# Local attention layers: stage order, ScalarE clamp, and the row maximum subtracted in PSUM by TensorE

**Trace summary.** The page is one execution under the profiler, slowest core; times in us unless marked ns, Lnnn a source line. Parts: engine busy times, 40 slices in busy tenths (PEclk is TensorE's granted clock), DMA queues, the critical chain, the costliest instruction groups (busy, mean ns, idle before and its releaser), DMA issues. The chain is left out here.

```text
span 566.6 us, 14080 instructions; the slowest of 8 cores (561.7 to 566.6 us)
## 1 busy us (share of the span) xinstructions
PE 492.5 (87%) x5048; PEld 356.3 (63%) x5048; DVE 460.6 (81%) x968; ACT 413.7 (73%) x844; POOL 268.9 (47%) x225
## 2 busy tenths in 40 slices
PE   0668599999855999999998968999999999999983
PEld 0433244444334778787787756878877887788762
DVE  5659378988097999999996978999999999889652
ACT  3842378778715788788887886878887898889753
POOL 5051111000068656755665487576567656665500
PEclk9975679999967999999999999999999999999997
DMA  5069611000003224222353103622234402521210
GB/s 140 1 118 271 240 38 38 3 1 1 2 1 87 67 72 115 75 59 60 108 158 110 39 19 96 192 75 67 57 104 141 126 22 56 156 74 48 55 51 10
DMA packets 24292, 44.67 MB, mean 79 GB/s; under 512 B 4896, under 2 KB 9264, under 8 KB 23840
## 3 DMA queue, kind: packets, MB, share of 16 engines
q1 hardware_dynamic: 22672, 41.89, 25.8%
q0 software_dynamic: 688, 1.41, 1.7%
q10 hardware_dynamic: 864, 0.47, 0.4%
HBM read 19.50 MB, written 0.13 MB: 35 GB/s over the span
## 5 line engine op out<-in xcount | busy, mean ns | idle before, releaser
L816 POOL TENSOR_TENSOR rotn<-rot,rnorm 128x512 f32<-128x512 f32 x82 | 84.8, 1044 | 81.7 <-ACT rnorm L1042 69.7
L466 DVE TENSOR_REDUCE part<-ps_s 128x2 f32<-128x1024 f32 x64 | 77.0, 1223 | 21.1 <-PE ps_s L558 20.0
L510 ACT ACTIVATE prob<-ps_e 128x512 f32<-128x512 f32 x128 | 69.6, 597 | 21.2 <-PE ps_e L582 19.4
L812 POOL TENSOR_TENSOR rot<-rot 128x512 f32<-128x512 f32 x42 | 53.5, 1275 | 43.0 <-DVE rot L882 43.0
L1014 ACT ACTIVATE kT<-turns 64x512 f32<-64x512 f32 x84 | 49.5, 589 | 9.5 <-PE turns L1121 8.3
L1121 PE MATMUL turns<-ident,rotn 128*128 128x128 f32 x328 | 47.6, 278 | 6.1 <-POOL rotn L816 3.6
L799 POOL TENSOR_TENSOR tab<-rope_sb,scales 128x256 f32<-128x256 f32 x21 | 19.4, 926 | 69.0 <-POOLq L395 62.9
L582 PE MATMUL ps_e<-qs,ks 32*128 32x256 f32 x256 | 46.5, 367 | 6.5 <-ACT prob L510 6.5
L1132 PE MATMUL qvp<-w_hi,x_hi 128*128 128x512 f32 x82 | 40.4, 493 | 13.3 <-issue 7.0
L582 PEld LDWEIGHTS ps_e<-qs,ks 32*128 32x128 f32 x256 | 29.0, 203 | 35.7 <-ACT prob L510 19.3
L807 POOL TENSOR_TENSOR rot<-rot 128x512 f32<-128x512 f32 x40 | 50.2, 1276 | 0.0
(11 more groups left out here) (159 smaller groups left out, 1243.7 us busy)
## 6 DMA issues: line engine op xcount, KB each, us to landing
vwin<-vtile SPq DMA_DIRECT2D x120, 128.0 KB, 2.4
w_raw<-in_lqkv SPq DMA_DIRECT2D x18, 512.0 KB, 4.0
vwin<-vtile SPq DMA_DIRECT2D x80, 64.0 KB, 2.0
wo_sb<-in_lwo SPq DMA_DIRECT2D x6, 512.0 KB, 4.9
w_sb<-in_lw SPq DMA_DIRECT2D x6, 384.0 KB, 5.4
ks<-w_hi SPq DMA_DIRECT2D x8, 256.0 KB, 8.0
w_sb<-in_lw SPq DMA_DIRECT2D x6, 192.0 KB, 5.4
xin<-in_x_all SPq DMA_DIRECT2D x4, 256.0 KB, 8.2
```

The lines of the kernel that those rows point to most:

```text
L466: dve.tensor_reduce(part[:, d % 2, t, :, c:c + 1], ps_s[:, SSLOT["scores", u] % SRING], AX.X, ALU.max).then_inc(v_max, 1)
L510: act.activation(prob[:, i % PSLOTS], ps_e[:, ESLOT["exp", i] % ERING], ACT.Exp, scale=GD ** -0.5).then_inc(a_exp, 1)
L812: pool.tensor_tensor(rot[:, 1, HEADS[h]], rot[:, 1, HEADS[h]], rot2[:, 1, HEADS[h]], ALU.add).then_inc(g_addk[h], 1)
L816: pool.tensor_tensor(rotn[:, part, HEADS[h]], rot[:, part, HEADS[h]], rnorm[:, part, HEADS[h]].unsqueeze(2).broadcast_to([P, PAIRS, HD]), ...
```

**Timings so far.**

| | before |
|---|---|
| median of 3 runs | 570.88 us |
| the profiled execution's own time | 568.34 us |
| its span, slowest core (others 561.7 to 563.6, one 566.3) | 566.6 us |
| PE matmul busy | 492.5 us, 87% |
| PE weight load busy | 356.3 us, 63% |
| DVE busy | 460.6 us, 81% |
| ACT busy | 413.7 us, 73% |
| POOL (GpSimd) busy | 268.9 us, 47% |
| granted TensorE clock, mean of the slowest core | 0.944 |

**Computes.**

```python
DIM, DEPTH, HEADS, DIM_HEAD, WINDOW, INNER = 128, 6, 16, 64, 32, 1024
def l2norm(t):
    return t / jnp.maximum(jnp.linalg.norm(t, axis=-1, keepdims=True), 1e-12)
def attn_layer(x, Wqkv, qs, ksc, Wo):
    q, k, v = heads(jnp.split(x @ Wqkv, 3, -1))
    q = l2norm(q) * qs                       # then rotary tables, the same for k
    k = l2norm(k) * ksc
    ...
    # each window of 32 queries looks at 64 keys: its own window and the one before
    sim = jnp.einsum('bhwie,bhwje->bhwij', bq, bk2) * QK_SCALE
    sim = jnp.where(mask, -jnp.finfo(sim.dtype).max, sim)
    attn = jax.nn.softmax(sim, -1)
    out = jnp.einsum('bhwij,bhwje->bhwie', attn, bv2)
    return out.transpose(0, 2, 1, 3).reshape(b, n, INNER) @ Wo
for i in range(DEPTH):
    x = attn_layer(shift_tokens(x), Wqkv[i], q_scale[i], k_scale[i], Wo[i]) + x
    x = ffn_layer(shift_tokens(x), ln_g[i], ln_b[i], W1[i], b1[i], W2[i], b2[i]) + x
```

**Patch.**

- DVE's `clamp_q` and `clamp_k` (the maximum of the sum of squares with 1e-24) go. ACT's `norms_q` and `norms_k` wait for the sums themselves and clamp with a Relu with bias -1e-24, and the Ln after it has bias 1e-24: one more ACT instruction of 128x16 in each.
- DVE's `less_max` goes. `maxima` writes the negated maximum as fp32r, and a new PE stage `subtract_max` adds it to the scores where they are in PSUM: one matmul of 512 columns per half, identity times the broadcast negated maximum.
- ACT's `exponentials` reads PSUM and writes SBUF, where it read and wrote SBUF. `keys` of the next step now waits for the exponential (`a_exp`), not for the subtraction.
- The lists of stages of all four compute engines have a new order, with other lags.

```diff
...
@@ -829,9 +831,9 @@
                 need(pool, p_tk[h], kv(n - 1))
                 normalize(1, h, g_mulk[h])
 
-            run(((normalize_k, 1, 2, kv), (split_share, None, 1, kv), (add_q, 1, 1, at), (add_q, 0, 1, at),
-                 (normalize_q, 0, 1, at), (normalize_q, 1, 1, at), (add_k, 0, 1, kv), (normalize_k, 0, 1, kv),
-                 (table, None, 0, kv), (add_k, 1, 1, kv)))
+            run(((add_q, 0, 1, at), (normalize_q, 0, 1, at), (add_k, 0, 1, kv), (normalize_q, 1, 1, at),
+                 (normalize_k, 0, 1, kv), (add_k, 1, 1, kv), (normalize_k, 1, 1, kv), (table, None, 0, kv),
+                 (split_share, None, 1, kv), (add_q, 1, 0, at)))
 
         @block.vector
         def _(dve):
...
@@ -898,6 +903,7 @@
 
             def sum_q(n, h):
                 dve.wait_ge(a_sqq[h], at(n))
+                need(dve, a_clq, at(n - 1))
                 dve.tensor_reduce(ssum[:, 0, HEADS[h]], sq[:, 0, HEADS[h]], AX.X, ALU.add).then_inc(v_ssq[h], 1)
                 if (n, h) == (0, 0):
 
@@ -906,31 +912,14 @@
 
             def sum_k(n, h):
                 dve.wait_ge(a_sqk[h], kv(n))
+                need(dve, a_clk, kv(n - 1))
                 dve.tensor_reduce(ssum[:, 1, HEADS[h]], sq[:, 1, HEADS[h]], AX.X, ALU.add).then_inc(v_ssk[h], 1)
-
-            def clamp_q(n):
-                for h in BOTH:
-                    dve.wait_ge(v_ssq[h], at(n))
-                need(dve, a_lnq, at(n - 1))
-                dve.tensor_scalar(clamped[:, 0], ssum[:, 0], 1e-24, None, ALU.max).then_inc(v_clq, 1)
-
-            def clamp_k(n):
-                for h in BOTH:
-                    dve.wait_ge(v_ssk[h], kv(n))
-                need(dve, a_lnk, kv(n - 1))
-                dve.tensor_scalar(clamped[:, 1], ssum[:, 1], 1e-24, None, ALU.max).then_inc(v_clk, 1)
 
             def maxima(n, h):
                 dve.wait_ge(p_s[h], at(n))
-                dve.tensor_reduce(mx[:, HEADS[h]], ks[:, h, :].rearrange("p (h k) -> p h k", k=KEYS), AX.X,
-                                  ALU.max).then_inc(v_max[h], 1)
-
-            def less_max(n, h):
-                dve.wait_ge(v_max[h], at(n))
-                need(dve, p_pt[h], at(n - 1))
-                dve.tensor_tensor(prob[:, HEADS[h]], ks[:, h, :].rearrange("p (h k) -> p h k", k=KEYS),
-                                  mx[:, HEADS[h]].unsqueeze(2).broadcast_to([P, PAIRS, KEYS]),
-                                  ALU.subtract).then_inc(v_sub[h], 1)
+                need(dve, p_less[h], at(n - 1))
+                dve.tensor_reduce(less[:, HEADS[h]], ks[:, h, :].rearrange("p (h k) -> p h k", k=KEYS), AX.X,
+                                  ALU.max, negate=True).then_inc(v_max[h], 1)
 
             def denominators(n, h):
                 dve.wait_ge(a_exp[h], at(n))
@@ -1000,13 +989,12 @@
                     last = dve.tensor_tensor(XS[HIGH, c + P:c + P + 1], edge[HIGH], YS[HIGH, c + P:c + P + 1], ALU.add)
                 last.then_inc(v_x, 1)
 
-            run(((divide, 1, 2, at), (residual_x, None, 3, fed), (clamp_k, None, 1, kv), (split_x_high, None, 0, kv),
-                 (split_x_low, None, 0, kv), (rotate_k, 1, 1, kv), (split_share, None, 0, kv), (sum_q, 1, 0, at),
-                 (rotate_q, 1, 0, at), (rotate_q, 0, 0, at), (residual_y, None, 2, at), (sum_q, 0, 0, at),
-                 (maxima, 0, 1, at), (clamp_q, None, 0, at), (less_max, 0, 1, at), (maxima, 1, 1, at),
-                 (less_max, 1, 1, at), (denominators, 0, 1, at), (scale_y, None, 2, fed), (sum_k, 0, 0, kv),
-                 (gain_y, None, 2, fed), (rotate_k, 0, 0, kv), (denominators, 1, 1, at), (sum_k, 1, 0, kv),
-                 (gated, None, 2, fed), (divide, 0, 1, at)))
+            run(((split_x_high, None, 0, kv), (rotate_k, 1, 1, kv), (split_x_low, None, 0, kv),
+                 (residual_y, None, 2, at), (sum_q, 1, 0, at), (split_share, None, 0, kv), (rotate_q, 1, 0, at),
+                 (maxima, 0, 1, at), (maxima, 1, 1, at), (rotate_q, 0, 0, at), (denominators, 0, 1, at),
+                 (scale_y, None, 2, fed), (sum_q, 0, 0, at), (gain_y, None, 2, fed), (rotate_k, 0, 0, kv),
+                 (sum_k, 0, 0, kv), (denominators, 1, 1, at), (gated, None, 2, fed), (divide, 0, 1, at),
+                 (divide, 1, 1, at), (sum_k, 1, 0, kv), (residual_x, None, 2, fed)))
 
         @block.scalar
         def _(act):
@@ -1026,16 +1014,24 @@
                                ACT.Square).then_inc(a_sqk[h], 1)
 
             def norms_q(n):
-                act.wait_ge(v_clq, at(n))
-                act.activation(lognorm[:, 0], clamped[:, 0], ACT.Ln).then_inc(a_lnq, 1)
+                act.wait_ge(v_const, 4)
+                for h in BOTH:
+                    act.wait_ge(v_ssq[h], at(n))
+                act.activation(clamped[:, 0], ssum[:, 0], ACT.Relu, bias=tiny[:, 0:1]).then_inc(a_clq, 1)
+                act.wait_ge(a_clq, at(n))
+                act.activation(lognorm[:, 0], clamped[:, 0], ACT.Ln, bias=tiny[:, 1:2]).then_inc(a_lnq, 1)
                 act.wait_ge(a_lnq, at(n))
                 for h in BOTH:
                     need(act, g_mulq[h], at(n - 1))
                 act.activation(rnorm[:, 0], lognorm[:, 0], ACT.Exp, scale=-0.5).then_inc(a_nq, 1)
 
             def norms_k(n):
-                act.wait_ge(v_clk, kv(n))
-                act.activation(lognorm[:, 1], clamped[:, 1], ACT.Ln).then_inc(a_lnk, 1)
+                act.wait_ge(v_const, 4)
+                for h in BOTH:
+                    act.wait_ge(v_ssk[h], kv(n))
+                act.activation(clamped[:, 1], ssum[:, 1], ACT.Relu, bias=tiny[:, 0:1]).then_inc(a_clk, 1)
+                act.wait_ge(a_clk, kv(n))
+                act.activation(lognorm[:, 1], clamped[:, 1], ACT.Ln, bias=tiny[:, 1:2]).then_inc(a_lnk, 1)
                 act.wait_ge(a_lnk, kv(n))
                 for h in BOTH:
                     need(act, g_mulk[h], kv(n - 1))
...
@@ -1069,8 +1065,9 @@
                 copy(qT[:, PAIR[h], :].rearrange("p q t -> p (q t)"), turns[:, h, :]).then_inc(a_qT[h], 1)
 
             def exponentials(n, h):
-                act.wait_ge(v_sub[h], at(n))
-                act.activation(prob[:, HEADS[h]], prob[:, HEADS[h]], ACT.Exp).then_inc(a_exp[h], 1)
+                act.wait_ge(p_less[h], at(n))
+                need(act, p_pt[h], at(n - 1))
+                act.activation(prob[:, HEADS[h]].rearrange("p h k -> p (h k)"), ks[:, h, :], ACT.Exp).then_inc(a_exp[h], 1)
 
             def save_pT(n, h):
                 act.wait_ge(p_pt[h], at(n))
@@ -1107,12 +1104,12 @@
 
             act.wait_ge(p_turned, 1)
             act.activation(ot[:], norm[:, 0:OWN], ACT.Copy).then_inc(a_turned, 1)
-            run(((save_qT, 1, 2, at), (save_kT, 0, 2, kv), (save_kT, 1, 2, kv), (square_y, None, 3, fed),
-                 (norms_q, None, 1, at), (exponentials, 0, 2, at), (deviation, None, 3, fed), (square_k, 0, 1, kv),
-                 (exponentials, 1, 2, at), (save_pT, 0, 2, at), (square_k, 1, 1, kv), (save_pT, 1, 2, at),
-                 (gelu, None, 3, fed), (carry_keys, 0, 1, kv), (carry_keys, 1, 1, kv), (save_v, 1, 1, kv),
-                 (norms_k, None, 1, kv), (save_oT, 0, 2, at), (save_v, 0, 1, kv), (square_q, 1, 0, at),
-                 (save_oT, 1, 2, at), (save_qT, 0, 1, at), (square_q, 0, 0, at)))
+            run(((carry_keys, 0, 1, kv), (save_oT, 0, 2, at), (norms_k, None, 1, kv), (save_oT, 1, 2, at),
+                 (save_qT, 0, 1, at), (save_v, 0, 1, kv), (save_qT, 1, 1, at), (save_kT, 0, 1, kv),
+                 (carry_keys, 1, 1, kv), (square_q, 1, 0, at), (save_kT, 1, 1, kv), (square_q, 0, 0, at),
+                 (square_y, None, 2, fed), (exponentials, 0, 1, at), (exponentials, 1, 1, at),
+                 (deviation, None, 2, fed), (square_k, 0, 0, kv), (save_pT, 1, 1, at), (save_pT, 0, 1, at),
+                 (norms_q, None, 0, at), (gelu, None, 2, fed), (square_k, 1, 0, kv), (save_v, 1, 0, kv)))
 
         @block.tensor
         def _(pe):
@@ -1137,7 +1134,7 @@
                 project(qvp, 0, n, h).then_inc(p_q[h], 1)
 
             def keys(n, h):
-                need(pe, v_sub[h], at(n - 1))
+                need(pe, a_exp[h], at(n - 1))
                 need(pe, v_rotk[h], kv(n - 1))
                 project(ks, 1, n, h).then_inc(p_k[h], 1)
                 if (n, h) == (0, 1):
...
@@ -1178,6 +1175,13 @@
                                          kT[:, h * (PAIRS // 2) + p, :, c * WIN:c * WIN + KEYS], start=False, stop=True,
                                          skip_group_check=True)
                 last.then_inc(p_s[h], 1)
+
+            def subtract_max(n, h):
+                pe.wait_ge(v_max[h], at(n))
+                pe.wait_ge(v_const, 10)
+                pe.matmul(ks[:, h, :].rearrange("p (h k) -> p h k", k=KEYS), ident_m[:],
+                          less[:, HEADS[h]].unsqueeze(2).broadcast_to([P, PAIRS, KEYS]), start=False, stop=True,
+                          skip_group_check=True).then_inc(p_less[h], 1)
 
```

(30 more changed lines are left out.)

**Predicted.** From 150 us on, PE (375.8 of 416 us busy) and DVE (357.8) were taken to bind almost together. Order winning back 18 us less 12 us of added matmuls gave a 6 us gain: 565 us, range 550 to 582.

**After the run.** Change in run time: +3.6%.

The changed kernel takes 588.66 us (median of 4 runs, 585.98 to 593.99) against 569.89 us for the kernel before (median of 4 runs): a ratio of 1.036, 95% interval 1.030 to 1.042. It is slower by about 19 to 21 us. The ratio leaves disturbed runs out.

What follows compares the result with a forecast made beforehand.

Steps and rivals of the forecast that it cites:

- a better order may win back about 18 us: Stage order from 150 us on: with DVE relieved of 42 us, about 18 of PE's 40 us idle come back.
- the 14 us of the q clamps: On DVE: 20 clamps of q at 0.70 us each go, counted as 14 us of work removed.
- The 42 us off VectorE: DVE loses 40 subtractions (27.5 us), 20 q clamps (14 us) and small k clamps: some 42 us in all.
- PE's extra 12 us: On PE: 40 added matmuls of 512 columns, about 12 us if pipelined, at most 15 at 0.379 us each.
- a gain of 6 us: Whole kernel: 18 us won back by order less 12 us of added matmuls, giving 565 us.
- The clamp on ScalarE: On ACT: some 40 tiny clamps, each below an exponential's 0.63 us; ACT stays behind PE.
- The way to the other side: Order wins nothing, PE pays 15 us and waits a little for exponentials: about 585 us; slower by over 2% had chance 0.20.

**Why the prediction was wrong.**

The change gives VectorE (DVE) less work and TensorE 40 matmuls more, in a new order of stages. The forecast was 565 us with a range of 550 to 582; the kernel takes 588.66 us, 3.6% slower than before.

- **The main cause was in no term of the sum.** The new order sets VectorE's cast of the next layer's weights (128x1024, 15 times) beside GpSimd's subtraction, which lasts 2.37 us and makes the low part of the weights (they are used as a high and a low part). In 11 of 15 cases the cast took 1.8 to 2.4 us instead of 0.68, and each time it ended 0.55 us after that subtraction. It stands ahead of the row maxima, and the new TensorE stage that subtracts them waits: the wait of TensorE (PE) for the maxima was 12.6 us from 210 to 520 us, with gaps up to 2.1 us, and behind some of the gaps the granted clock fell. With that GpSimd subtraction moved by one place alone, 14 of 15 casts took 0.68 us and one 0.93, the wait fell to 1.4 us and the kernel took 564.96 us, a ratio of 0.999 to the kernel before. With the cast alone moved to where VectorE is idle, it took 567.58 us, a ratio of 1.002, though most casts were still held. Step by step (a step is one tile of one layer), the kernel after is 21.8 us longer than the one with the subtraction moved, and 21.3 of these lie in the 11 steps with a held cast.
- **The step that failed: "a better order may win back about 18 us" of PE's 40 us of idle time.** From 150 us to the end, PE was idle for 40.8 us before and for 50.5 us in the changed kernel: the order added 10 us of idle time. With the subtraction moved, so without the held casts, it was 38.6 us: 2 us won back, not 18. The step took the order as a thing that can only fill PE's idle time, and each instruction's duration as its own. The trace of before had a sign that durations are not: the clamp of q, 128x16 elements, had a mean of 0.699 us, while the same clamp of k had a median of 0.158. The prediction booked the 14 us of the q clamps as work. The shortest took 0.164 us and the median one 0.977; one that started at 343.33 us, while GpSimd was in an addition that had started at 342.99, ended at 344.30. The 14 long ones each ended 0.03 us after a GpSimd instruction that they overlapped, and the 6 that overlapped none took 0.164 to 0.166 us. At 0.165 us each, the 20 would have been 3.3 us, so most of the 14.8 us recorded was time held by GpSimd.
- **The 42 us off VectorE:** by the trace of before it was 46 us (27.5 for the subtractions, 14.8 and 3.9 for the clamps), but its busy time from 150 us on fell by only 22: the held casts put back 17 us and splits of x (0.40 us in the median instead of 0.29) another 3. Even where the casts were not held and VectorE's busy time fell by 33 us (324.4 instead of 357.8), the kernel was not faster than before.
- **PE's extra 12 us** was about right in size by the distance between starts: behind the second subtracting matmul of a pair the next matmul starts 0.32 us later, and 40 times that is 12.8 us, an estimate. (Recorded durations are longer, 0.479 us each and 19.2 us in all, above the prediction's bound of 15.) It did not show as busy time once the hold was gone: 376.15 us from 150 us on, against 375.80 before. There PE issues 3269 matmul instructions from 210 to 520 us where the kernel before issues 3243, and the mean step is 18.0 us against 18.1. What made room for the added matmuls is not shown. In the changed kernel the busy time grew to 383.7 us, 8 us more, part of it in stretches with the lower clock. So a gain of 6 us was forecast for relief less added work, and none was measured even without the hold (ratio 0.999, 0.996 to 1.003).
- **The clamp on ScalarE** was rightly held to be cheap: 0.31 us each, under the bound of 0.63.
- **The way to the other side** was put at 585 us, by an order that wins nothing and exponentials that are waited for. The number is near by luck: the mechanism is not the one of the changed kernel, where the waits of PE from 210 to 520 us name no exponential. It is the mechanism of another kernel, the new arithmetic in the old order: there PE waited 11.1 us for exponentials from 210 to 520 us, and the kernel took 591.5 us.

How the 21 us divide is an estimate from the steps. Five steps with a held cast and the clock at 1.00 were 1.4 to 1.7 us longer each. Four in which the mean clock fell to 0.91 or 0.92 were 2.9 to 3.0 us longer. So the clock behind the gaps makes some 6 us and the waits some 14; one step of 1.2 us is not divided. No run held the clock fixed.

**What to carry to other kernels.**

When a static order of stages is changed, compare the durations of the instructions that were not changed; a duration that grows from 0.68 to 2.3 us is a wait that the list of waits doesn't show. The kinds of VectorE instruction that were held here (casts, clamps and gains with all operands in SBUF, and subtractions of two SBUF operands) should not stand ahead of critical work while a long GpSimd instruction runs; put them where VectorE is idle anyway, or make GpSimd's long instruction depend on work behind them. Then look again, since the hold can move: with GpSimd's subtraction moved, the casts were free and the gains of the layer norm were held instead. Arithmetic and order belong together: the new arithmetic in the old order cost 4.7%, the old arithmetic in the new order 8.3% (held casts included), and both together, with one entry of a list moved, nothing.

**What the runs showed of the hardware.**

- A hold by GpSimd is booked as busy time of the VectorE instruction, not as idle time: the cast shows 2.37 us for 0.68 us of work, and the waits name only VectorE. What betrays it is the end: every held cast ended 0.55 us after the GpSimd instruction, every held clamp 0.03 us.
- The Trainium skill says in "SBUF — State Buffer", section "Who interferes with whom", that a VectorE instruction with two SBUF inputs contends with a GpSimd instruction that reads SBUF. The trace agrees: the subtraction that gives the low part of x, with both inputs in SBUF, has 0.291 us at the least, 0.293 in the median and 0.293 at most before, and 0.276, 0.402 and 0.882 after; the 13 of 21 that took 0.400 us or more each ended 0.15 us after a GpSimd multiplication.
- Reductions kept their time beside GpSimd instructions, from PSUM (the maxima, 0.687 us in the mean before and 0.682 after) and from SBUF (55 of the 82 sums of squares in the kernel after started while GpSimd was at work, and took 0.652 to 0.687 us).
- A PE that stood still for 2.05 us, after a stretch in which it was busy 2.73 of 5 us, had a mean granted clock of 0.66 in the next 5 us. A shorter gap, of 1.4 us before 254.49 us, was followed by 0.66 in the window from 255 us as well. Other gaps were followed by no fall: those of 1.3 to 1.5 us before 275.90, 405.45 and 446.88 us in the kernel after, and one of 1.87 us before 340.77 us in the kernel before. The same wait for ScalarE, 1.85 us long, was followed by 0.57 in the window from 330 us in the kernel after, and by 1.00 where GpSimd's subtraction was moved.
